# Who waits for the gather ring's free groups: SyncE, or GpSimd itself

**Trace summary.** How to read it: one execution, slowest core, us unless ns; L and a number is a source line. 1 busy time by engine, 2 the same in 40 slices (tenths; PEclk the granted TensorE clock), 3 DMA queues, 4 the chain that set the end, 5 groups by cost and what they waited for, 6 DMA issues and landing times. The chain is left out here.

```text
span 10908.4 us, 134712 instructions
## 1 busy us (share of the span) xinstructions
PE 6188.3 (57%) x24674; PEld 4882.4 (45%) x24675; DVE 5014.9 (46%) x12212; ACT 1331.2 (12%) x3940; POOL 5584.6 (51%) x4923
## 2 busy tenths in 40 slices
PE   4788885774656666645554455555555632222565
PEld 2677774553544444433333334444443432222454
DVE  6444446886544444445554222242222411114888
ACT  2111111221322222200000000010000300000000
POOL 3555550000068888866665677747777156662000
PEclk9787887987877777766666677777777655555798
DMA  4555555553067777754443333323333156663354
GB/s 149 157 163 158 166 168 195 169 169 104 2 111 104 104 104 105 104 121 131 131 131 95 94 90 89 88 79 88 88 90 89 55 168 191 193 192 103 123 169 154
DMA packets 835101, 1359.20 MB, mean 125 GB/s; under 512 B 112278, under 2 KB 488660, under 8 KB 834980
## 3 DMA queue, kind: packets, MB, share of 16 engines
q0 software_dynamic: 315328, 634.04, 26.2%
q1 hardware_dynamic: 385684, 562.46, 15.8%
q10 hardware_dynamic: 133968, 161.50, 4.7%
HBM read 943.05 MB, written 414.50 MB: 124 GB/s over the span
## 5 line engine op out<-in xcount | busy, mean ns | idle before, releaser
L1002 POOL DMA_INDIRECT rows_in<-table,gidx x2352 | 2476.7, 1053 | 1259.7 <-issue 653.1
L1090 PE MATMUL ps_p<-rows_in,hot 128*128 x5280 | 1792.3, 499 | 1683.1 <-issue 524.3
L1090 PEld LDWEIGHTS ps_p<-rows_in,hot 128*128 128x128 f32 x5280 | 1259.6, 250 | 2177.3 <-issue 1963.9
L1708 POOL DMA_INDIRECT scatter_sums<-regionC,idx x880 | 1388.0, 1577 | 305.6 <-issue 249.9
L956 DVE TENSOR_TENSOR regionC<-regionC,ps_p 128x257 f32 (+2 forms) x1320 | 558.9, 423 | 1572.0 <-DVEq L953 983.8
L1450 PE MATMUL ps_p<-regionA 128*128 128x265 f32 (+1 forms) x3520 | 968.1, 435 | 429.4 <-DVE regionC L956 197.1
L1002 POOL DMA_INDIRECT regionC<-table,gidx x784 | 809.7, 1033 | 673.4 <-POOLq L1001 432.2
L1002 POOL DMA_INDIRECT regionB<-table,gidx x784 | 829.1, 1058 | 600.3 <-POOLq L1001 382.0
L1450 PEld LDWEIGHTS ps_p<-regionA 128*128 128x128 f32 x3520 | 735.0, 214 | 662.3 <-DVE regionC L956 241.9
L1911 PE MATMUL psS<-dst_scores,regionA 128*128 x1760 | 393.3, 362 | 883.6 <-PEq L1909 526.6
L1911 PEld LDWEIGHTS psS<-dst_scores,regionA 128*128 128x128 f32 x1760 | 383.6, 330 | 893.4 <-issue 893.4
(11 more groups left out here) (302 smaller groups left out, 7563.8 us busy)
## 6 DMA issues: line engine op xcount, KB each, us to landing
regionA<-edge_rows SPq DMA_DIRECT2D x880, 256.0 KB, 3.2
edge_rows<-regionB SPq DMA_DIRECT2D x196, 512.0 KB
edge_rows<-regionC SPq DMA_DIRECT2D x392, 256.0 KB
regionC<-srcrow_d SPq DMA_DIRECT2D x220, 256.0 KB
scatter_sums<-zero_rows ACTq DMA_DIRECT2D x8, 6400.0 KB, 42.4
regionA<-scatter_sums ACTq DMA_DIRECT2D x49, 1024.0 KB
rows_in<-table,gidx POOLq DMA_INDIRECT x2352
regionB<-rrow_d ACTq DMA_DIRECT2D x110, 256.0 KB
```

The source lines that it names most:

```text
L1002: g.indirect_dma_start(out=rows_of(k % (ring * per)), out_offset=None, in_=table, in_offset=bass.IndirectOffsetOnAxis(ap=gidx[:, k:k + 1], ...
L1090: x = te.matmul(ps[(u.c * VG + j) % NB][:, 0:width], hot[:, b, 2 * j + k, :], at_tile(G, slot[j] * 2 + k), start=k == 0, stop=k == 1)
L1708: g.indirect_dma_start(out=scat, out_offset=bass.IndirectOffsetOnAxis(ap=idx[:, b, j:j + 1], axis=0), in_=sums[:, b, j, :], in_offset=None ...
```

**Old kernel.**

| what | us |
| --- | --- |
| median of 3 runs | 10905.41 |
| lowest and highest | 10883.87 and 10935.53 |
| the profiled execution | 10910.2 |
| span of the profiled execution | 10908.4 |

**Task.**

```python
# layer 0 (attention, 4 heads)
feat = xl[src] + xr[dst]
feat = jnp.where(feat >= 0, feat, NEG_SLOPE * feat)
logits = jnp.einsum('ehc,hc->eh', feat, att)
...
# layer 1, first of its two sums
out = jax.ops.segment_sum(w[:, None] * support[col], row, num_segments=x.shape[0])
...
# layer 2, twice (before the product with W_msg, which the kernel moves behind the sum)
msg = x[src] @ W_msg + b_msg
agg = jax.ops.segment_sum(msg, dst, num_segments=n_nodes)
```

**Patch.** GpSimd reads `visits_by` itself, four groups at a time into registers, and waits for `s_add` or `s_used` to reach the count of the group whose place it is about to fill. SyncE only waits for landed groups and tells them. In `attention_fetch0` GpSimd also waits for the store of the old group to DRAM, and SyncE waits for all stores at the end. Layer 3's gather keeps its hand-over under a new name.

```diff
--- before.py
+++ after.py
@@ -161,7 +161,7 @@
         step_full = sem('s_step_full')
         s_landed = Count(sem('s_landed'))
         s_used = Count(sem('s_used'))
-        ring_free = [sem(f's_ring_free{b}') for b in range(RG0)]
+        group_free = sem('s_group_free')
         hot_ready = [sem(f's_hot_ready{b}') for b in (0, 1)]
         s_add = Count(sem('s_add'))
         s_load = [Count(sem(f's_load{b}')) for b in (0, 1)]
@@ -964,8 +964,7 @@
         def s_add_start(v, nbank):
             v.sem_inc(s_add.sem, nbank)
 
-        def landed_groups(sp, s_rows, used, unused, ring, keep=None, kept=None):
-            regs = registers(sp, 'by_visit', 1)
+        def landed_groups(sp, s_rows, ring, keep=None):
 
             def group(u):
                 b = u.c % ring
@@ -973,33 +972,34 @@
                 if keep:
                     keep(u, b)
                 sp.sem_inc(s_landed.sem, 1)
-
-            def release(u):
-                b = u.c % ring
-                done = of_visits(sp, visits_by[0:1, :], u.val, regs, NV)[0]
-                if kept:
-                    kept(u, b)
-                sp.wait_ge(used.sem, done + (used.base + unused))
-                sp.sem_inc(ring_free[b], 1)
-            for b in range(ring):
-                sp.sem_inc(ring_free[b], 1)
-            for t_ in turns(sp, NEG, ring, 1):
-                if t_.has(0):
-                    group(t_.at(0))
-                if t_.has(1):
-                    release(t_.at(1))
-            for b in range(ring):
-                sp.wait_ge(ring_free[b], 1)
-                sp.sem_inc(ring_free[b], -1)
-
-        def gather(g, table, rows_of, s_rows, ring, per, free):
+            for t_ in turns(sp, NEG, ring, 0):
+                group(t_.at(0))
+
+        def gather(g, name, table, rows_of, s_rows, ring, used, unused, kept=None):
+            top_row = g.to_reg(NP - 1)
+            regs = registers(g, f'by_visit_{name}', VG)
+            for n in range(NEG):
+                b, old = (n % ring, n - ring)
+                if old >= 0:
+                    if old % VG == 0:
+                        done = of_visits(g, visits_by[0:1, :], old, regs, NV)
+                    g.wait_ge(used.sem, done[old % VG] + (used.base + unused))
+                    g.sem_inc(group_free, 1)
+                    if kept:
+                        kept(g, old, b)
+                    g.wait_ge(group_free, 1)
+                    g.sem_inc(group_free, -1)
+                for k in range(n * EG, n * EG + EG):
+                    g.indirect_dma_start(out=rows_of(k % (ring * EG)), out_offset=None, in_=table, in_offset=bass.IndirectOffsetOnAxis(ap=gidx[:, k:k + 1], axis=0), bounds_check=top_row, oob_is_err=True).then_inc(s_rows[b].sem, 16)
+
+        def gather_eights(g, table, rows_of, s_rows, ring, free):
             top_row = g.to_reg(NP - 1)
             for k in range(ET):
-                b = k // per % ring
-                if k % per == 0:
+                b = k // GS % ring
+                if k % GS == 0:
                     g.wait_ge(free[b], 1)
                     g.sem_inc(free[b], -1)
-                g.indirect_dma_start(out=rows_of(k % (ring * per)), out_offset=None, in_=table, in_offset=bass.IndirectOffsetOnAxis(ap=gidx[:, k:k + 1], axis=0), bounds_check=top_row, oob_is_err=True).then_inc(s_rows[b].sem, 16)
+                g.indirect_dma_start(out=rows_of(k % (ring * GS)), out_offset=None, in_=table, in_offset=bass.IndirectOffsetOnAxis(ap=gidx[:, k:k + 1], axis=0), bounds_check=top_row, oob_is_err=True).then_inc(s_rows[b].sem, 16)
 
         def plain_pass(name, table, acc, acc_flat, width, weighted, fold=None, own=None):
             NB = 4
@@ -1038,7 +1038,7 @@
                             loaded(sp)
                             sp.sem_inc(aux_full[0], 1)
                             sp.sem_inc(aux_full[1], 1)
-                        landed_groups(sp, s_rows, s_add, NB, RG)
+                        landed_groups(sp, s_rows, RG)
 
                     @block.scalar
                     def _(a):
@@ -1071,7 +1071,7 @@
 
                     @block.gpsimd
                     def _(g):
-                        gather(g, table, lambda k: G[:, k, 0:D], s_rows, RG, EG, ring_free)
+                        gather(g, name, table, lambda k: G[:, k, 0:D], s_rows, RG, s_add, NB)
 
                     @block.tensor
                     def _(te):
@@ -1233,13 +1233,16 @@
                         def keep(u, b):
                             sp.dma_start(Eb[bass.ds(u.val * 2, 2), :, :].rearrange('a p c -> p a c'), G[:, b * EG:(b + 1) * EG, :].rearrange('p (a k) c -> p a (k c)', k=2)).then_inc(s_keep[b].sem, 16)
 
-                        def kept(u, b):
-                            sp.wait_ge(s_keep[b].sem, (u.val - b) // RG0 * 16 + 16 + s_keep[b].base)
-                        landed_groups(sp, s_rows, s_used, 0, RG0, keep, kept)
+                        landed_groups(sp, s_rows, RG0, keep)
+                        for b in range(RG0):
+                            sp.wait_ge(s_keep[b].sem, len(range(b, NEG, RG0)) * 16 + s_keep[b].base)
 
                     @block.gpsimd
                     def _(g):
-                        gather(g, T0, lambda k: G[:, k, :], s_rows, RG0, EG, ring_free)
+
+                        def kept(g, n, b):
+                            g.wait_ge(s_keep[b].sem, (n - b) // RG0 * 16 + 16 + s_keep[b].base)
+                        gather(g, 'att0', T0, lambda k: G[:, k, :], s_rows, RG0, s_used, 0, kept)
 
                     @block.scalar
                     def _(a):
@@ -1883,7 +1886,7 @@
 
                     @block.gpsimd
                     def _(g):
-                        gather(g, T4, lambda k: G[:, k, :], s_rows, R3, GS, free3)
+                        gather_eights(g, T4, lambda k: G[:, k, :], s_rows, R3, free3)
 
                     @block.scalar
                     def _(a):
```

**After the run.** The kernel needs nearly the same time, 0.25% less.

The kernel after takes 10871.65 us (median of 20 runs, 10848.01 to 10895.62), the kernel before 10897.23 us (20 runs, 10869.65 to 10935.53): a ratio of 0.9975, 95% interval 0.9966 to 0.9984. That is 26 us less. I had forecast 280 us less.

A forecast was written before the change was run, and what follows sets the result against it. It took the hand-over around the gather ring, through SyncE's one stream, as the bound. Savings of 340 us less 60 us of new GpSimd work gave 10905 - 280 = 10625 us, range 10400 to 10860.

The forecast's parts named there:

- could keep up: Plain passes: TensorE and VectorE are busy for only about half of a pass, so they could keep up.
- The reading that TensorE and GpSimd are both idle: At 7505 us GpSimd had waited 3.51 us for a place, TensorE 3.13 us for SyncE's word; SyncE's one stream was the reason.
- The sum: Gather passes: 120 us off layer 1, 60 us off each layer 2 pass, 100 us off layer 0; 340 us before new work.
- the 165 us of waiting: Second pass of layer 2: about 165 us left in which GpSimd waits, beyond its busy time and the gathers' issue.
- For layer 0: Layer 0 pass: TensorE is busy for 1185 of 1423 us, so only about 100 us of the wait can go.
- GpSimd's new work: Four gather passes: 49 register loads in each, partly beneath the gathers; 0.3 us exposed for each of 196, 60 us.
- The slower rival: GpSimd's register loads drain its queue, 3 us each, 590 us in all, to about 11150 us; slower by over 0.5%: chance 0.09.

**Why the prediction was wrong.**

The main cause: in the three plain passes (one in layer 1, two in layer 2) GpSimd waits for VectorE's adds, not for SyncE, and the adds are late since TensorE and VectorE get their instructions out slowly when GpSimd gathers back to back for long. The change took a messenger out of the chain and left its slowest link. GpSimd's waits for a place in layer 1 were 205.6 us by SyncE's word before and are 202.0 us by the count itself after, and 189.0 us of these end with an add of VectorE. TensorE's waits for SyncE to tell of landed groups fell from 229.2 to 21.3 us there, as they were meant to, but its waits for VectorE's adds rose from 173.9 to 451.1 us.

Two experiments show the hold-up. Both are compared with the kernel after in which the loaded counts are raised to at least 0, below which they never lie (10957.32 us, against 10967.94 us before on its chip). With pauses of 0.60 to 0.85 us behind every second gather, 284 us in each pass, VectorE's idle time on "issue" (booked on nothing that the profile shows) ahead of its one-hots in layer 1 fell from 142.6 to 8.7 us, GpSimd's waits for VectorE from 211.8 to 45.5 us, and the pass became only 103.5 us longer; the passes of layer 2 became 205.4 and 200.8 us longer. With plain DMAs of the same bytes, issued by SyncE, the idle time was 4.6 us, and the same TensorE and VectorE work took 713.3 us instead of 1254.3, and in layer 2 449 instead of 1174 us. That last difference is mostly GpSimd's own time for 784 gathers, 1027 us of each pass at 1.01 and 0.30 us each.

Point by point:

- That TensorE and VectorE "could keep up", read from engines that are busy for half of a pass, is the step that failed. It is true of their work and false of their pace beside the gathers. Eight small VectorE instructions (the one-hots) that take 2.15 us after a pause of GpSimd took 8.8 us in the stretch before it. The profile before had the sign of it, in these waits of layer 1 (us in total, times, longest us), which the prediction doesn't count:

```profile
DVE regionB L956 <- issue: 124.6, 53, 7.0
...
DVE hot L944 <- issue: 65.9, 115, 3.2
```

- The reading that TensorE and GpSimd are both idle because SyncE doesn't tell of landed groups took two waits that end at the same time for cause and effect. Both ended shortly after adds of VectorE. With the products left out and TensorE's word given by its queue, GpSimd's own waiting gave passes of 1239.9, 1219.3 and 1223.4 us and SyncE's stream 1228.2, 1239.6 and 1218.5 us: the stream has no price of its own that shows.
- The sum took 120, 60 and 60 us off the plain passes. They changed by +6.5, -10.7 and -3.5 us. Its room in layer 2 was also read too large: the 165 us of waiting in the second pass come from a window that starts 78 us before the first gather, and GpSimd's waits for a place within the pass were 101.7 us (215.2 less the one of 113.5 at its start).
- For layer 0 it took off 100 us, and 23.4 us came in the traces. That may be the spread from one execution to the next: in seven later runs on other chips, whose layer 0 is that of the kernel after but for the clamped or constant counts, its gathers took 1386.7 to 1445.7 us, and 1439.6 us in one with SyncE's stream. Why the rest of the 100 us didn't come is open. GpSimd's waits for a place there fell from 382.0 to 340.4 us, and TensorE was busy for 1200.87 of 1400 us; no run was aimed at that pass.
- Where the 26 us of the result lie isn't settled; on a second chip the kernel after, with clamped counts, came out at 0.999 (0.9975 to 1.0004) of before.
- GpSimd's new work was set at 60 us. One load of four counts takes 0.32 us (median of 191 in the trace), so the size of a load was right and its exposure wrong: with the counts as constants the kernel took 10956.62 us against 10957.32 us, and the price is below what the runs tell apart. The Trainium skill, in "Runtime: NRT & Kernel Launch", Instruction fetch mechanics, gives about 200 ns a register for a register load, which by that page is one from HBM; here the four counts come from SBUF, and 0.32 us for all four is less than half of that.
- The slower rival, loads that drain GpSimd's queue at 3 us each, didn't come: the longest of the 191 took 1.0 us.

What stays open is the path by which the gathers hold the others up, and why only after long rows of them: in layer 1 of the kernel after all 29 eights of one-hots that took over 3 us began in the 11th gather of a row without a pause or later. The run with direct DMAs rules out the bytes and the landings as such (229 GB/s there against 88 GB/s), but it changed the kind of DMA, its queue and its issuer together. The Trainium skill's "GPSIMD Engine Reference", Key points, says that GpSimd shares its SBUF interfaces with VectorE and contends with VectorE instructions in a two-port mode or with two SBUF inputs. The trace of the run without products shows weight loads and matmuls of TensorE on constants held up as well, one of them about every 0.7 us, so that sharing can't be all of it.

**What to carry to other kernels.**

A wait that ends with a messenger's word says nothing on the messenger: follow it to the instruction that raised the count, and ask whether that one was late. Engines that are half busy can still be the late ones; idle time booked on "issue" between instructions that wait for nothing is the sign, and one repeated short run of instructions (here eight one-hots, 2.15 us undisturbed) measures it. Before making a gathering GpSimd wait less, check what its pauses do for the others. In these passes 1027 of some 1150 to 1220 us are the gathers' own time and gaps, which points to fewer or cheaper gather instructions as the way to a faster kernel; no run here tried that with the right rows.

**What the runs showed of the hardware that was not expected.**

- In long rows of indirect gathers, one every 1.32 us, TensorE and VectorE fell to one instruction in about 0.7 to 1.4 us, where their own time is 0.19 to 0.35 us. In the timeline shown this lasted some 2.5 us into the pause that followed, and was over at its end.
- ScalarE was late too, and the trace doesn't tell whether by its own instruction or by TensorE's word. In the second pass of layer 2 after, TensorE's transposes are recorded at 7479.13 us, and ScalarE, which waited for nothing else, copied their result at 7490.10 us, shortly after GpSimd's gathers had paused (GpSimd's last start was at 7486.57 us, its next at 7491.45 us):

```profile
7479.13 0.63 PE L1098 MATMUL ps_own_T<-ident,own_tile 128*128 128x128 f32 x2
...
7490.10 0.39 ACT L1061 ACTIVATE own_T<-ps_own_T 128x256 f32<-128x256 f32 x1 [26.33 <-ACTq L1060]
```

- A memset of 0.11 us on GpSimd cost some 0.04 us where nothing waited for it (44 us for 1176), and 0.60 to 0.85 us where the next gather waited for its end.
